# Second mixture of experts: the rows of a tile are asked for three tiles ahead of use in place of four

## The diff under test

Between the weights of tile n and those of tile n+1, SyncE asked for the rows of tile n + 4; now it asks for those of tile n + 3. The opening requests, ahead of the loop, are one fewer. Buffers, waits of each request and all other engines stay as they are.

```diff
             for n in range(WR):
                 fetch_weights(n)
                 fetch_rows(n + 1)
-            for n in range(WR + 1, XR):
+            for n in range(WR + 1, XR - 1):
                 fetch_rows(n)
             for n in range(WR, NTILE):
                 fetch_weights(n)
-                if n + XR - WR < NTILE:
-                    fetch_rows(n + XR - WR)
+                if n + XR - WR - 1 < NTILE:
+                    fetch_rows(n + XR - WR - 1)
```

## The program it belongs to

```python
flat = _rmsnorm(x, ln2_w).reshape(-1, Cx)
probs = jax.nn.softmax(flat @ router_w.T, axis=-1)
tp, ti = jax.lax.top_k(probs, TOPK)                    # TOPK = 2 of NE = 8
tp = tp / (jnp.sum(tp, axis=-1, keepdims=True) + 1e-09)
weights = jnp.sum(tp[..., None] * jax.nn.one_hot(ti, NE, dtype=flat.dtype), axis=1)
out = jnp.zeros_like(flat)
for e in range(NE):
    hh = jax.nn.silu(flat @ w1[e].T) * (flat @ w3[e].T)  # 341 hidden
    out = out + weights[:, e:e + 1] * (hh @ w2[e].T)
return x + out.reshape(Bx, Tx, Cx)
```

## Baseline

| | us |
|---|---|
| time, median of 3 runs | 1874.39 |
| lowest and highest | 1871.58, 1875.15 |
| time of the profiled execution | 1867.75 |
| its span in the profile | 1865.9 |
| TensorE busy in the span | 1571.5 (84%) |
| VectorE busy in the span | 1357.7 (73%) |
| GpSimd busy in the span | 956.3 (51%) |
| first and last weight request of the second mixture | 1516.1, 1788.3 |
| weight request to landing, median (lowest, highest) | 7.0 (5.3, 8.3) |

### Profiler output for the unedited kernel

One profiled execution on the slowest core, in us unless ns is written; L12 is line 12 of the kernel. 1 busy time (PEld: TensorE's weight loads), 2 busy tenths in 40 slices (PEclk: granted clock), 3 DMA queues, 4 the chain that ended last, 5 costly groups with the idle time before them and its releaser, 6 DMA issues. The chain is left out here.

```text
span 1865.9 us, 31548 instructions
## 1 busy us (share of the span) xinstructions
PE 1571.5 (84%) x9012; PEld 1294.0 (69%) x9012; DVE 1357.7 (73%) x3677; ACT 980.3 (53%) x2200; POOL 956.3 (51%) x903
## 2 busy tenths in 40 slices
PE   5899999999957884599999995998888649999980
PEld 4677777777745663388888884777777537777760
DVE  3576767767667875688888884799998538777764
ACT  1323232323245663377777774777777326666650
POOL 1135354545457443866666602478878625555560
PEclk9999999999979997699999996899989569999995
DMA  7856464645147772333333311111212145666638
GB/s 205 248 144 161 103 169 110 158 120 142 43 132 218 242 229 71 55 65 58 58 61 57 56 29 25 31 49 52 58 51 64 36 189 181 222 228 222 234 136 270
DMA packets 141461, 232.39 MB, mean 125 GB/s; under 512 B 21654, under 2 KB 78746, under 8 KB 136230
## 3 DMA queue, kind: packets, MB, share of 16 engines
q1 hardware_dynamic: 102646, 167.31, 31.8%
q0 software_dynamic: 38560, 62.66, 13.0%
q10 hardware_dynamic: 144, 1.11, 0.2%
HBM read 126.62 MB, written 91.53 MB: 117 GB/s over the span
## 5 line engine op out<-in xcount | busy, mean ns | idle before, releaser
L2625 POOL DMA_INDIRECT halves<-f_yr,f_xr x156 | 152.9, 980 | 165.4 <-DVE f_yr L2563 126.7
L402 POOL DMA_INDIRECT rows<-g_row,g_slot_i x128 | 131.3, 1026 | 154.2 <-DVE g_slot_i L382 119.5
L1471 ACT ACTIVATE a_probs<-a_scores,a_top 128x128 f32<-128x128 f32 x512 | 163.7, 392 | 81.6 <-DVE a_top L1566 79.9
L1652 POOL DMA_INDIRECT x_sb<-results,slot_at x112 | 174.9, 1561 | 38.0 <-issue 26.3
L1562 DVE SCALAR_TENSOR_TENSOR a_scores<-a_adj,a_w_edge,a_bank 128x128 f32<-128x128 f32 x512 | 142.9, 341 | 33.2 <-PE a_bank L118 32.9
L2302 POOL DMA_INDIRECT rows<-a_row,a_slot_i x128 | 126.7, 990 | 53.3 <-issue 48.1
L1384 PEld LDWEIGHTS a_bank<-a_v_ones,a_probsT 128*128 128x128 f32 x1024 | 124.3, 192 | 0.1
L1384 PE MATMUL a_bank<-a_v_ones,a_probsT 128*128 128x17 f32 x1024 | 123.4, 253 | 0.0
L116 PE MATMUL g_bank<-g_h_hi,g_conv_hi 128*128 128x512 f32 x272 | 121.6, 447 | 0.0
L2552 DVE TENSOR_TENSOR f_work<-f_work,f_bank 128x512 f32<-128x512 f32 x117 | 80.4, 687 | 50.0 <-PE f_bank L118 50.0
L116 PE MATMUL a_bank<-a_k_blocks,a_q_hi 128*128 128x512 f32 x192 | 115.7, 603 | 0.0
(11 more groups left out here) (419 smaller groups left out, 4905.2 us busy)
## 6 DMA issues: line engine op xcount, KB each, us to landing
f_wt<-w_dram SPq DMA_DIRECT2D x39, 1152.0 KB, 7.0
rows<-vacant SPq DMA_DIRECT2D x128, 260.0 KB, 5.5
f_xr<-rows SPq DMA_DIRECT2D x39, 260.0 KB, 2.9
results<-f_yr SPq DMA_DIRECT2D x39, 256.0 KB, 2.9
w_dram<-g_split SPq DMA_DIRECT2D x32, 288.0 KB, 2.5
a_k_blocks<-a_k_split SPq DMA_DIRECT2D x128, 64.0 KB
a_k_blocks<-a_k_split SPq DMA_DIRECT2D x64, 128.0 KB
f_work<-halves SPq DMA_DIRECT2D x16, 512.0 KB, 5.0
```

The costliest lines, as they stand in the source:

```text
L402: p.indirect_dma_start(rows, bass.IndirectOffsetOnAxis(ap=slot_i[:, par, k, b:b + 1], axis=0), row[:, par, b, k, :], None).then_inc(sent[p ...
L1471: i = a.activation(probs[:, u % 2, bass.ts(h, N)], src[:, bass.ts(h, N)], ACT.Exp, bias=top[:, u % 2, h:h + 1])
L1652: p.indirect_dma_start(x_sb[:, GB * g + b, :], None, io["results0"], bass.IndirectOffsetOnAxis(ap=c["slot_at"][:, at:at + 1], axis=0), com ...
L2625: p.indirect_dma_start(halves, bass.IndirectOffsetOnAxis(ap=tile_row(n, b, D + 1, D + 2).bitcast(U32), axis=0), yr[:, n % YR, b, :], None, ...
```

## On the chip

New time over old: 0.9915, so faster.

| | before | after |
|---|---|---|
| median of 7 runs, us | 1875.15 | 1860.09 |
| lowest and highest, us | 1871.58, 1883.56 | 1848.05, 1865.54 |
| ratio to before | | 0.9915, 95% interval 0.989 to 0.9939 |
| span of the profiled execution, us | 1865.9 | 1848.6 |
| starts of the first and the last matmul `f_bank<-f_xt_hi,f_wt` of L116, us | 1521.7, 1808.9 | 1515.9, 1791.1 |

The kernel is 15.1 us faster by the medians, and the interval of the ratio puts the gain between 11.4 and 20.6 us. Only 287.2 - 275.2 = 12.0 us of that lie in the tiles of the second mixture; 5.8 us are already there when the first tile starts.

What follows compares the result with a forecast made beforehand. It took a three-tile loop of scatter, rows request and weights to bound the second mixture's tiles, with TensorE nearly saturated. 1874.39 us less 9.0 us of pauses, plus about half a microsecond, gave 1865.8 us, range 1861 to 1871 us.

Steps and rivals of the forecast that it cites:

- The direction and the mechanism: Second mixture's tiles: rows request waiting for a scatter blocks weights in SyncE's queue, a three-tile loop; faster, chance 0.82.
- That one tile of slack is enough: Weights of tile n+1 stand behind scatter n-5, gaining some 7 us of slack, far more than the pauses seen.
- The size of the pauses: TensorE's waits for weights in the second mixture: 12.0 us in 11 waits, less the first tile's 3.0 us: 9.0 us.
- That one execution stands for the median: The 9.0 us of TensorE pauses, read from the profile before, was taken off the time of 1874.39 us.
- That a little comes back as other waits: On TensorE, perhaps half a microsecond of the gain returns as waits for operands.
- The way to lose, a lower clock without pauses: TensorE's clock at 0.95 lengthens 241 us of busy time by about 12.7 us, kernel 1878 us; chance of slower 0.03.

## Looking back

### Why the prediction was wrong

**What was predicted and what came.** 1865.8 us, with a range of 1861 to 1871 us, was forecast, from 9.0 us of pauses less half a microsecond; the median was 1860.09 us, 15.1 us below before. The direction and the mechanism were right. The size was too small, and the range missed the median by 0.9 us. (Two sums are slightly off: 1874.39 - 9.0 + 0.5 is 1865.9, and with the 12.7 us of the lower clock 1878.6 in place of 1878.)

**The main cause, shown.** Before, SyncE asked for the rows of tile n+4 ahead of the weights of tile n+1, and this request had to wait until the scatter of tile n-4 had landed. The weights behind it, which took 7.38 us to land in one lap of the trace, came too late for TensorE. After the change the request waits for the scatter of tile n-5, one tile earlier, and past the first tile TensorE's weight loads no longer wait for weights at all, where they waited 11.6 us before. With rows still four tiles ahead but nine buffers, so that the scatter waited for is that of tile n-5, the kernel took 1857.73 us (0.9924 of before). With rows three tiles ahead as in the change, but seven buffers, so that it is again the scatter of tile n-4, it took 1873.37 us (1.0001). So the lead brings nothing by itself; the gain comes from which tile's scatter SyncE's request waits on. With six buffers the same loop closes over two tiles in place of three, and the time was 1936.97 us.

**That one tile of slack is enough: right.** After the change TensorE is busy for 50.00 us of each 50 in the tiles. With rows only two tiles ahead, which moves the wait back once more, the tiles took 275.0 us against 275.2 us: there was nothing left to win.

**The size of the pauses: the step that failed.** The forecast took 9.0 us from the waits of the matmul instructions, and confirmed it with the gaps in TensorE's busy time, which is the same record read twice. The tiles became 12.0 us shorter in the first pair of executions and 14.5 us in the second. One pause of the kernel before, on TensorE's timeline (start, duration, what; idle time before it in brackets), shows where the rest hides; the first fence has the matmuls, the second the weight loads:

```profile
1608.85 0.39 PE L118 MATMUL f_bank<-f_h_hi,f_wt 128*128 128x512 f32 x1
1609.07 0.64 PE L2478 MATMUL f_bank<-ident,f_yt 128*128 128x128 f32 x4
1611.20 0.50 PE L116 MATMUL f_bank<-f_xt_hi,f_wt 128*128 128x512 f32 x1 [1.50 <-DMA f_wt<-w_dram]
1611.54 0.40 PE L117 MATMUL f_bank<-f_xt_lo,f_wt 128*128 128x512 f32 x1
1611.77 0.40 PE L118 MATMUL f_bank<-f_xt_hi,f_wt 128*128 128x512 f32 x1
...
1617.93 0.64 PE L2478 MATMUL f_bank<-ident,f_yt 128*128 128x128 f32 x4
1618.32 0.48 PE L116 MATMUL f_bank<-f_xt_hi,f_wt 128*128 128x512 f32 x1
1618.64 0.40 PE L117 MATMUL f_bank<-f_xt_lo,f_wt 128*128 128x512 f32 x1
```

```profile
1609.05 0.42 PEld L2478 LDWEIGHTS f_bank<-ident,f_yt 128*128 128x128 f32 x4 [0.24 <-ACT f_yt L2520]
1611.20 0.19 PEld L116 LDWEIGHTS f_bank<-f_xt_hi,f_wt 128*128 128x128 f32 x1 [1.74 <-DMA f_wt<-w_dram]
```

In a row, matmuls start 0.23 us apart and are recorded as 0.39 or 0.40 us long: their records overlap. The tail of the last one before a pause counts as busy while nothing follows it. At the next tile, which isn't held, the matmul behind the four transposes (L2478) starts 1618.32 - 1617.93 = 0.39 us after the first of them; here it starts 1611.20 - 1609.07 = 2.13 us after, so 1.74 us late. The one behind it starts 0.34 us later, against 0.32 us at the next tile, so little more is lost. The matmul's row says 1.50, the weight load's 1.74. Over all tiles but the first, the matmul rows add up to 9.0 us in 10 waits and the weight load rows to 11.6 us in 11, against the 12.0 us by which the tiles shrank in this pair:

```profile
PEld f_bank L116 <- DMA f_wt<-w_dram: 11.6, 11, 2.0
PE f_bank L116 <- DMA f_wt<-w_dram: 9.0, 10, 1.7
```

The Trainium skill says in Perfetto Trace Analysis, "Identifying the Most-Contended Engine", that the busy share of matmuls is not a good measure of how close a kernel is to the roofline (the most that the chip could do), since matmuls are pipelined, and to use that of the weight loads (LDWEIGHTS). For the pauses of this kernel the trace agrees: 9.0 us by the matmuls, 11.6 us by the weight loads, 12.0 us gained.

**That one execution stands for the median: a second miss in the same term.** The forecast took the trace before as typical, though that execution took 1867.75 us, 6.6 us less than the median of 1874.39 us. A second execution of the same kernel (1872.24 us) had tiles of 290.0 us instead of 287.2 us. Its weight loads waited 12.9 us, and one pause cost more than its length. After it the matmuls start 0.42 to 0.43 us apart for a while, and the granted clock of the stretch 1780 to 1785 us is 0.79:

```profile
PEld f_bank L116 <- DMA f_wt<-w_dram: 12.9, 12, 2.2
```

```profile
1777.35 0.50 PE L116 MATMUL f_bank<-f_xt_hi,f_wt 128*128 128x512 f32 x1 [1.93 <-DMA f_wt<-w_dram]
...
1781.06 0.63 PE L116 MATMUL f_bank<-f_xt_hi,f_wt 128*128 128x512 f32 x1
1781.49 0.63 PE L117 MATMUL f_bank<-f_xt_lo,f_wt 128*128 128x512 f32 x1
...
1786.07 0.48 PE L116 MATMUL f_bank<-f_xt_hi,f_wt 128*128 128x512 f32 x1
...
1793.17 0.48 PE L116 MATMUL f_bank<-f_xt_hi,f_wt 128*128 128x512 f32 x1
```

From the start of this tile to that of the next it is 1786.07 - 1777.35 = 8.72 us, against 1793.17 - 1786.07 = 7.10 us for the tile after it: 1.6 us lost on top of the pause. 12.9 and 1.6 us make up the 14.5 us between 290.0 us and the changed kernel's 275.5 us. So the pauses, with what follows them, are worth 12.0 us by one pair of executions and 14.5 us by the other, where the forecast had 9.0 us. Put in place of the 9.0 us in its sum, they give 1862.9 and 1860.4 us; the median was 1860.09 us.

The changed kernel's median was 15.1 us lower; its interval, 11.4 to 20.6 us, holds both. The rest is of the size by which executions differ ahead of the mixture: over eight executions of six kernels its first tile started between 1515.4 and 1522.6 us, and in each the first weights were asked for before any instruction that differs between the kernels had run. Whether all of the rest is such spread is left open: both traces of the kernel before lie at the late end of it, at 1521.7 and 1522.3 us, though a kernel whose weights were held still longer started earliest.

**That a little comes back as other waits: wrong, and small.** Half a microsecond was deducted for it. Past the first tile no wait for weights is listed, and TensorE has no gap in the stretches read.

**The way to lose, a lower clock without pauses: did not happen, and the runs show the opposite.** The granted clock stayed at 1.00 in the stretches after the change. It was the pauses that were followed by a lower clock: once in the second execution of the kernel before, as shown, and once with seven buffers, after a pause of 1.80 us (0.83 from 1790 to 1800 us). The forecast had nothing for this in the gain.

### What to carry to other kernels

In an in-order queue, look at what stands behind a wait, not only at what waits: an early request whose buffer comes free late holds an urgent one, and asking for it later, or one buffer more, both cure it. If the chain of waits goes round a loop, count over how many tiles the loop closes; that, and not the lead, decided the time here. Take the size of TensorE's pauses from its weight loads or from the starts of its instructions tile by tile, and from more than one execution where the loop and the engine run at nearly the same pace.

### What the runs showed of the hardware beyond that

Pauses can cost TensorE more than their own length, and more often where they are longer. In the kernel with six buffers the tiles were 87.0 us longer than after the change, but the weight loads' waits behind the first tile add up to 70.0 us. After this pause the matmuls first start 0.23 us apart, from 1624.68 us on 0.42 to 0.43 us, and from 1628.08 us on 0.23 us again:

```profile
1623.87 0.50 PE L116 MATMUL f_bank<-f_xt_hi,f_wt 128*128 128x512 f32 x1 [2.32 <-DMA f_wt<-w_dram]
1624.21 0.40 PE L117 MATMUL f_bank<-f_xt_lo,f_wt 128*128 128x512 f32 x1
1624.44 0.43 PE L118 MATMUL f_bank<-f_xt_hi,f_wt 128*128 128x512 f32 x1
1624.68 0.63 PE L116 MATMUL f_bank<-f_xt_hi,f_wt 128*128 128x512 f32 x1
1625.10 0.63 PE L117 MATMUL f_bank<-f_xt_lo,f_wt 128*128 128x512 f32 x1
1625.53 0.63 PE L118 MATMUL f_bank<-f_xt_hi,f_wt 128*128 128x512 f32 x1
...
1628.08 0.39 PE L116 MATMUL f_bank<-f_xt_hi,f_wt 128*128 128x512 f32 x1
1628.31 0.39 PE L117 MATMUL f_bank<-f_xt_lo,f_wt 128*128 128x512 f32 x1
```

The granted clock of its stretch from 1530 to 1860 us is 0.94, against 1.00 after the change. So pauses come here with spells at the lower of the clock's two levels, 1.2 GHz in place of 2.4. The Trainium skill gives these two levels in TensorE: Matmul & The Clock Gate, "Part 1: The HAM clock gate", with 426.7 ns from start to start of a 512-column matmul at the lower one; the 0.42 to 0.43 us here agree. In the kernel before, whose pauses were 2.2 us at most, such spells were rare: none in the first execution, whose five stretches from 1550 to 1800 us all have a clock of 1.00, and one in the second, 1.6 us lost.

With nine row buffers, the ninth of which moves what is allocated behind it in SBUF, TensorE did 1223 matmuls from 1530 to 1780 us where the changed kernel's second execution did 1232, both at a clock of 1.00 and 250.00 us busy. Its tiles took 278.1 us in place of 275.5 us. This is one trace, and what slows the matmuls was not looked into: that it is the place in SBUF is not shown.
